# Moving the sum's copy, skip and turn back to the start of each period of a Mamba layer's scan, and re-spreading the projections on TensorE

**Profiler page.** One profiled execution on the slowest core, in us unless ns is written; L12 is line 12 of the kernel. 1 busy time (PEld: TensorE's weight loads), 2 busy tenths in 40 slices (PEclk: granted clock), 3 DMA queues, 4 the chain that ended last, 5 costly groups with the idle time before them and its releaser, 6 DMA issues. The chain is left out here.

```text
span 1763.8 us, 23766 instructions; the slowest of 8 cores (1719.3 to 1763.8 us)
## 1 busy us (share of the span) xinstructions
PE 1501.6 (85%) x7276; PEld 947.3 (54%) x7276; DVE 1488.7 (84%) x1757; ACT 1241.0 (70%) x3011; POOL 1347.9 (76%) x745
## 2 busy tenths in 40 slices
PE   1879878999899989897999889888999676649996
PEld 0345545655556555554566555555565554537763
DVE  5479989888988889989898899899888999884664
ACT  1477897688867887888678878897688767634430
POOL 0079999889978898989888899999898989940100
PEclk9888998888778879999888899998888787779998
DMA  7260136111901163015301351135112730120111
GB/s 231 83 200 24 36 99 196 36 43 46 249 30 42 42 179 110 27 58 168 103 30 67 120 150 37 53 119 165 36 37 68 209 99 19 51 75 17 35 37 41
DMA packets 40750, 152.89 MB, mean 87 GB/s; under 512 B 6613, under 2 KB 6837, under 8 KB 34222
## 3 DMA queue, kind: packets, MB, share of 16 engines
q1 hardware_dynamic: 40046, 148.22, 27.3%
q0 software_dynamic: 576, 3.15, 0.5%
HBM read 113.85 MB, written 35.13 MB: 84 GB/s over the span
## 5 line engine op out<-in xcount | busy, mean ns | idle before, releaser
L1139 POOL TENSOR_TENSOR dbx<-u,bb 128x1024 f32<-128x1024 f32 x384 | 902.7, 2362 | 3.9
L739 ACT ACTIVATE p_da<-dt,neg_a 128x512 f32<-128x512 f32 x768 | 525.4, 688 | 12.8 <-DVE dt L974 3.2
L996 DVE TENSOR_TENSOR_SCAN h<-p_da,state_h,dbx 128x512 f32<-128x512 f32 x384 | 484.7, 1268 | 44.1 <-ACT p_da L739 26.7
L986 DVE TENSOR_TENSOR_SCAN p_da<-p_da,state_v,dbx 128x512 f32<-128x512 f32 x384 | 484.0, 1275 | 5.9 <-issue 3.6
L1150 POOL TENSOR_TENSOR h<-h,cc 128x512 f32<-128x512 f32 x240 | 305.4, 1273 | 124.2 <-ACT state_h L776 99.8
L1321 PEld LDWEIGHTS p_yt<-ident,hc_v 128*128 128x128 f32 x1536 | 214.3, 160 | 135.8 <-issue 97.4
L1321 PE MATMUL p_yt<-ident,hc_v 128*128 128x128 f32 x1536 | 270.3, 309 | 15.3 <-DVE hc_v L1006 15.1
L1234 PE MATMUL p_g<-xs,win 128*128 128x512 f32 x504 | 270.4, 659 | 0.0
L1006 DVE TENSOR_TENSOR hc_v<-cc,p_da 128x512 f32<-128x512 f32 x384 | 251.9, 666 | 2.6 <-PE p_yt L1321 2.4
L1230 PE MATMUL p_g<-xb,cdiag 128*128 128x512 f32 x336 | 185.0, 656 | 0.0
L1321 PE MATMUL p_yt<-ident,h 128*128 128x128 f32 x960 | 172.4, 310 | 0.0
(11 more groups left out here) (180 smaller groups left out, 2001.7 us busy)
## 6 DMA issues: line engine op xcount, KB each, us to landing
bb<-bc_spill SPq DMA_DIRECT2D x32, 1024.0 KB, 15.8
cc<-bc_spill SPq DMA_DIRECT2D x16, 1024.0 KB, 13.1
xc_spill<-xc SPq DMA_DIRECT2D x24, 512.0 KB, 2.7
xj<-xc_spill SPq DMA_DIRECT2D x48, 256.0 KB, 4.2
zj<-z_spill SPq DMA_DIRECT2D x48, 256.0 KB, 2.7
z_spill<-zt SPq DMA_DIRECT2D x22, 512.0 KB, 4.1
cc<-bc_spill SPq DMA_DIRECT2D x8, 768.0 KB, 17.3
xc<-in_x SPq DMA_DIRECT2D x8, 768.0 KB, 16.6
```

Source lines behind the costliest of these rows:

```text
L739: nc.scalar.activation(p_da[ring_at(m, n) % RD][:], dt[:, d % 2, :], ACT.Exp, scale=neg_a[:, d, n:n + 1])\
L986: nc.vector.tensor_tensor_scan(psum, psum, dbx[:, e % RB, :], state_v[:, d, k:k + 1], ALU.mult, ALU.add).then_inc(s_scan, 1)
L996: nc.vector.tensor_tensor_scan(h[:, k, :], psum, dbx[:, e % RB, :], state_h[:, d, k:k + 1], ALU.mult, ALU.add).then_inc(s_scan, 1)
L1139: nc.gpsimd.tensor_tensor(dbx[:, (m * NS + n) % RB:(m * NS + n) % RB + PB, :], both, bb[:, n:n + PB, :], ALU.mult)\
```

**Timings so far.**

| what | value |
|---|---|
| time, median of 3 runs (lowest to highest) | 1752.19 us (1744.67 to 1760.69) |
| profiled execution: its own time, span of its slowest core (core 6) | 1765.63 us, 1763.8 us |
| spans and clocks of the cores | 1719.3 us at 0.940 (core 5) to 1763.8 us at 0.870 (core 6) |
| busy share of the span: TensorE, VectorE, ScalarE, GpSimd | 85%, 84%, 70%, 76% |
| scans, 700 to 1100 us (16 in a period) | 106 + 106, so 13.25 periods of 30.2 us |
| VectorE: scan, product with C, gate | 1.27, 0.67, 0.68 us |
| GpSimd: dt * x * B (8 in a period), product with C (5), clamp, dt * x | 2.36, 1.27, 1.48, 1.27 us |
| ScalarE: copy of the sum | 0.59 us |

**Task.**

```python
# x: (4, 384, 64, 64); L = 4096 tokens of 384
xn = layernorm(gn(x) tokens) * ln_w + ln_b
xb, z = split(xn @ in_proj_w.T)              # 2 x 768
xc = silu(depthwise_conv4(xb) + conv_b)
dt, Bm, Cm = split(xc @ x_proj_w.T)          # 24, 16, 16
dt = softplus(dt @ dt_w.T + dt_b);  A = -exp(A_log)
# for each token t, channel d, state n:
h[d,n] = exp(dt[d] * A[d,n]) * h[d,n] + dt[d] * x[d] * B[n]
y[d]   = sum_n h[d,n] * C[n]
out = ((y + xc * D) * silu(z)) @ out_proj_w.T
x = x + out
# then: x + attention over windows of 64 tokens of gn(x)
```

**Modification.** The products that lag by 2 and 5 slots are no longer added in the first slots of the next period: TensorE adds all of them before the period ends. The next period then opens with the skip (add_skip), the copy of the sum (copy_y) and the turn back, one after the other; before, the copy stood at slot 1 and the turn back at slot 4. The gate moves from scan 5 to scan 3 (the fourth). In five of six periods the dt projection and the first part of softplus stand at slot 4 (before 5), the clamp at 7 (before 10) and the logarithm at 6 (before 7). The turns of the three states that ScalarE multiplies move from slots 8, 10, 13 to 6, 9, 13. The input projection and the convolution are spread over slots 22 to 77 without the first 3 slots of each period; the out projection is spread over slots 5 to 21 of the next chunk, five steps of it already at slots 87 to 94; banks and semaphores follow.

```diff
--- before.py
+++ after.py
@@ -66,22 +66,26 @@
 PB = 2
 RV = 3
-TURN_STATE_AT, TIMES_CT_AT = (8, 10, 13), (8, 12, 14)
+TURN_STATE_AT, TIMES_CT_AT = (6, 9, 13), (6, 9, 13)
 LAG, LAG_V, LAG_G = 3, 2, 5
-OUT_BANK = (1, 1, 0)
-
-
-MEAN_AT, CENTRE_AT, SQUARE_AT = 0, (3, 7, 10), (3, 7, 8)
-VAR_AT, RSTD_AT, NORM_AT, LN_AFFINE_AT = 11, 10, (14, 15, 17), (15, 17, 18)
-OUT_AT, OUT_SLOTS, RESIDUAL_AT = (7, 12, 18), (3, 3, 1), (13, 17, 22)
-IN_AT, IN_SLOTS = (22, 41, 59), (18, 18, 19)
-COPY_LATER, SILU_LATER = 0, (9, 6, 3)
-X_AT, COPY_X_AT, TURN_C_AT, COPY_CT_AT, SCALE_AT = (78, 80, 81), 82, 85, 91, (86, 89, 94)
-
-
-COPY_Y_AT, TURN_AT, GATE_AT = 1, 4, 5
-DT_AT, SOFTPLUS_EXP_AT, SOFTPLUS_CLAMP_AT, SOFTPLUS_LOG_AT, DT_X_AT = 5, 5, 10, 7, 14
+
+
+MEAN_AT, CENTRE_AT, SQUARE_AT = 3, (5, 6, 8), (5, 6, 8)
+VAR_AT, RSTD_AT, NORM_AT, LN_AFFINE_AT = 10, 11, (13, 15, 17), (14, 16, 18)
+OUT_EARLY = (87, 88, 90, 92, 94)
+OUT_AT = ((None,) * len(OUT_EARLY) + (5,), (8, 8, 9, 9, 11, 12), (15, 19, 19, 20, 20, 21))
+RESIDUAL_AT = (7, 14, 23)
+QUIET = 3
+IN_SLOTS = [g for g in range(22, 78) if g % NS >= QUIET]
+SILU_AT = (48, 64, 80)
+X_AT, COPY_X_AT, TURN_C_AT, COPY_CT_AT, SCALE_AT = (78, 79, 83), 84, 86, 91, (86, 89, 94)
+
+
+GATE_AT, PACK_AT = 3, 5
+DT_AT, SOFTPLUS_EXP_AT, SOFTPLUS_CLAMP_AT, SOFTPLUS_LOG_AT = ((n,) * (ND - 1) + (last,) for n, last in
+                                                             ((4, 5), (4, 5), (7, 10), (6, 7)))
+DT_X_AT = 14
 SUM_AFTER = 11
@@ -102,11 +106,6 @@
 SERIES_SCALE, SERIES_MID, SERIES_REST = 3 ** -0.5, -0.75 * 3 ** -0.5, 0.8125
-def out_at(j, t):
-
-    return OUT_AT[j] + OUT_SLOTS[j] * t // ND
-
-
 def steps_of(k):
     return TAPS if 2 <= k % 6 < 4 else NJ
@@ -114,13 +113,13 @@
 def step_at(k, j):
-    third, before = k // 6, sum(steps_of(n) for n in range(k % 6)) + j
-    return IN_AT[third] + IN_SLOTS[third] * before // sum(steps_of(n) for n in range(6))
+    before = sum(steps_of(n) for n in range(k)) + j
+    return IN_SLOTS[len(IN_SLOTS) * before // sum(steps_of(n) for n in range(18))]
 def copy_at(k):
-    return step_at(k, steps_of(k) - 1) + COPY_LATER
+    return step_at(k, steps_of(k) - 1)
...
@@ -342,6 +341,7 @@
         s_yb = sem("yb_done")
         s_gate = sem("gated")
         s_om = sem("out_mm")
+        s_yr = sem("gated_read")
         s_res = sem("residual_done")
         s_stat = sem("stats_done")
         s_lna = sem("ln_act")
...
@@ -639,7 +639,7 @@
                 quad, part = k // 6, k % 6
                 t = 2 * quad + part % 2
-                src = p_g[1 - k % 2]
+                src = p_g[k % 2]
                 act.wait_ge(s_im, q * 18 + k + 1)
                 if part < 2:
                     nc.scalar.activation(xb[:, t % 2, 0:HALO], halo[:, t, :], ACT.Copy).then_inc(s_head, 1)
...
@@ -846,6 +846,7 @@
                 q = i + 1
                 for d in range(ND):
                     after = (i, d + 1) if d < ND - 1 else (q, 0)
+                    copy_y(i, d)
                     for n in range(NS):
                         if n in BY_DVE:
                             keep_state(i, d, n)
@@ -857,13 +858,11 @@
                         refill(m, n + (n > SUM_AFTER) + RD)
                         if n == SUM_AFTER:
                             refill(m, SUM_AFTER + 1 + RD)
-                        if q == NCH and d == 3 and n == COPY_Y_AT:
+                        if q == NCH and d == 3 and n == PACK_AT:
                             pack_heads()
-                        if n == COPY_Y_AT:
-                            copy_y(i, d)
-                        if n == SOFTPLUS_EXP_AT and after[0] < NCH:
+                        if n == SOFTPLUS_EXP_AT[d] and after[0] < NCH:
                             softplus_exp(*after)
-                        if n == SOFTPLUS_LOG_AT and after[0] < NCH:
+                        if n == SOFTPLUS_LOG_AT[d] and after[0] < NCH:
                             softplus_log(*after)
                         g = d * NS + n
                         if g in SCALE_AT and q + 1 < NCH:
@@ -881,8 +880,8 @@
                         for k in range(18):
                             if g == copy_at(k):
                                 copy_in(q, k)
-                            if k % 6 == 5 and g == copy_at(k) + SILU_LATER[k // 6]:
-                                silu(q, k // 6)
+                        if g in SILU_AT:
+                            silu(q, SILU_AT.index(g))
                         if g == COPY_X_AT:
                             copy_xd(q)
                         if g == COPY_CT_AT:
@@ -940,18 +939,20 @@
                 m, e = i * ND + d, (d - 1) % ND
                 dve.wait_ge(s_yb, m + 1 + C_ONE)
                 dve.wait_ge(s_zjl, m * 16 + C_ONE)
-                if d == 1:
-                    dve.wait_ge(s_om, i * NJ + NJ)
+                dve.wait_ge(s_yr, i * ND + d)
                 if i == 0 and d == 1:
                     dve.wait_ge(s_im, 18)
                 nc.vector.tensor_tensor(yg[:, e, :], zj[:], p_yt[(d + 1) % 2][:], ALU.mult).then_inc(s_gate, 1)
             def residual(i, j):
-                dve.wait_ge(s_om, i * NJ + j + 1)
+                if i < NCH and j == NJ - 1:
+                    dve.wait_ge(s_yr, i * ND + ND)
+                else:
+                    dve.wait_ge(s_om, i * (NJ - 1) + j + 1)
                 if j == 0:
                     dve.wait_ge(s_rl, i * 16 + 16)
-                src = p_g[OUT_BANK[j]] if i < NCH else last_out[j]
+                src = p_g[1] if i < NCH else last_out[j]
                 nc.vector.tensor_tensor(back[:, j, :], back[:, j, :], src[:], ALU.add).then_inc(s_res, 1)
             def statistics(i, j):
@@ -1180,7 +1181,7 @@
                             times_c(i, d, n - LAG)
                         if n < LAG and i + d > 0 and n - LAG + NS in BY_POOL:
                             times_c(*((i, d - 1) if d > 0 else (i - 1, ND - 1)), n - LAG + NS)
-                        if n == SOFTPLUS_CLAMP_AT and (d < ND - 1 or i + 1 < NCH):
+                        if n == SOFTPLUS_CLAMP_AT[d] and (d < ND - 1 or i + 1 < NCH):
                             softplus_clamp(*((i, d + 1) if d < ND - 1 else (i + 1, 0)))
                         if n == DT_X_AT and (d < ND - 1 or i + 1 < NCH):
                             dt_x(*((i, d + 1) if d < ND - 1 else (i + 1, 0)))
@@ -1198,11 +1199,13 @@
             pe.sem_inc(s_hgf, NPL)
             pe.sem_inc(s_yb, C_ONE)
             pe.sem_inc(s_om, C_OM)
+            pe.sem_inc(s_yr, C_YR)
             def mean(q):
                 pe.wait_ge(s_lna, q * 11 + 3)
                 pe.wait_ge(s_iev, q * 18)
+                pe.wait_ge(s_ct, q)
                 for j in range(NJ):
                     last = nc.tensor.matmul(p_g[0][:], mean_w[:], xs[:, j, :], start=j == 0, stop=j == NJ - 1)
                 last.then_inc(s_lnm, 1)
@@ -1220,12 +1223,11 @@
                 if j == 0:
                     if k == 0:
                         pe.wait_ge(s_lna, q * 11 + 11)
-                        pe.wait_ge(s_ct, q)
-                    if k >= 2:
+                    elif k == 1:
+                        pe.wait_ge(s_res, q * NJ + NJ)
+                    else:
                         pe.wait_ge(s_iev, q * 18 + k - 1)
-                    else:
-                        pe.wait_ge(s_res, (q - 1) * NJ + k + 2 + NJ)
-                dst = p_g[1 - k % 2][:]
+                dst = p_g[k % 2][:]
                 if 2 <= part < 4:
                     last = nc.tensor.matmul(dst, cdiag[:, t, j, :], xb[:, t % 2, j:j + CH],
                                             start=j == 0, stop=j == TAPS - 1)
@@ -1253,10 +1255,10 @@
             def project_x(q, third):
                 if third == 0:
-                    pe.wait_ge(s_iev, q * 18 + 17 if q else ND - 1)
+                    pe.wait_ge(s_iev, q * 18 + 17 if q else ND)
                 pe.wait_ge(s_si, q * 6 + 2 * third + 1 if q else third + 1)
                 for t in range(third * 2, third * 2 + 2):
-                    last = nc.tensor.matmul(p_g[1][0:64, :], wx[:, t, :], xc[:, t, :], start=t == 0, stop=t == ND - 1)
+                    last = nc.tensor.matmul(p_g[0][0:64, :], wx[:, t, :], xc[:, t, :], start=t == 0, stop=t == ND - 1)
                 if third == 2:
                     last.then_inc(s_xm, 1)
@@ -1272,15 +1274,16 @@
             def out_step(i, j, t):
                 if t == 0 and j == 0:
-                    pe.wait_ge(s_gate, i * ND + 1 + C_ONE)
-                    pe.wait_ge(s_ct, i + 1)
-                elif t == 0 and j == 1:
-                    pe.wait_ge(s_res, i * NJ + 1 + NJ)
+                    pe.wait_ge(s_iev, i * 18 + 18)
                 elif t == 0:
-                    pe.wait_ge(s_lnd, min(i * 6 + 12, NCH * 6))
-                last = nc.tensor.matmul(p_g[OUT_BANK[j]][:], wout[:, t, j, :], yg[:, t, :],
+                    pe.wait_ge(s_res, i * NJ + j + NJ)
+                if j == 0:
+                    pe.wait_ge(s_gate, (i - 1) * ND + t + 2 + C_ONE)
```

(38 more changed lines are left out.)

**Effect.** Change in run time: +4.2%.

The changed kernel took 1832.25 us (median of 10 runs, 1826.9 to 1861.62), the kernel before 1762.77 us (median of 10 runs beside it). The ratio is 1.042, 95% interval 1.038 to 1.047: slower by 4%, 70 us. The forecast was 1722 us, at most 1768. In some executions the cores of a die show a lower granted clock and take longer; the ratios, and all times and differences from here on, are those of the undisturbed executions, whose medians are 1831.0 us for the changed kernel and 1758.0 us for the kernel before, 73 us apart.

The account below looks back on a forecast made before the run. No engine alone bounds the 30.2 us period; VectorE, GpSimd and TensorE are near 90% busy. Of at most 72 us, less than half was taken for TensorE's waits: 30 us, giving 1722 us, 8 times in 10 between 1682 and 1768.

Parts of the forecast that it names:

- The limit: GpSimd's own work is 28.0 us a period, so no order of the work can go below that.
- The gate's wait: VectorE's avoidable wait for the turn back, 1.5 us a period, should nearly vanish; at most 72 us gained.
- the direct turn: At a period's start, the turn back is ready some 5 to 6 us after the last product; the gate stands behind 6.4 us.
- the 30 us that was forecast: Gain left after TensorE's waits: about 0.6 us a period, less than half of the 72 us limit.
- TensorE's idle time: At each period's end TensorE waits for the last product with nothing to fill in, perhaps 1 us.
- The strongest way to a slower kernel: TensorE falls behind after each turn, projections come late: 0.6 us more a period, 1781 us; slower by over 1% had 0.19.
- No computation is removed or added: Whole kernel: the change leaves the amount of computation as it was.

Follow-up runs that it names:

- the mended kernel: Changed kernel with the clamp back at slot 10, residual additions at slots 12 and 16, and out projection steps moved: 1709.1 us, 0.976 of the kernel before.

**Why the prediction was wrong.**

**The outcome.** The change made the kernel 4.2% slower (1762.77 to 1832.25 us) because it also moved two small instructions to slots where their inputs are not ready yet, on engines that run in order: softplus's clamp on GpSimd from slot 10 to slot 7, and the first residual addition on VectorE from slot 13 to slot 7. The runs with one thing put back are compared with medians of 1758.0 us for the kernel before and 1831.0 us for the changed kernel, 73 us apart. With the clamp alone put back to slot 10 the changed kernel took 1759.6 us; with the first two residual additions moved to slots 12 and 16 as well, and the out projection's steps with them, 1709.1 us. So in that order the clamp cost 71 us and the residual 51 us, and what remains of the change gains 49 us: 71 + 51 - 49 = 73 us. In the other order the residual's share is 20 us and the clamp's 102 us, as the two losses overlap.

**The limit was right.** The prediction put GpSimd's own work at 28.0 us a period as the floor. With the clamp and the residual additions put right, four of the six periods of a chunk took 28.0 to 28.8 us.

**The gate's wait vanished, as forecast.** The prediction read 1.5 us a period of VectorE waiting for the turn back, 72 us in all, and took the direct turn to be ready before the gate. On the slowest core this wait went from 79.8 us to 3.4 us. The first row is of the kernel before, the second of the changed one (total us, times, longest):

```profile
DVE yg L947 <- PE p_yt L1337: 79.8, 38, 5.1
```

```profile
DVE yg L945 <- PE p_yt L1340: 3.4, 4, 2.6
```

With the two misplaced instructions put right the gain was 49 us, between 27 and 59 us by the interval, so the 30 us that was forecast lies inside it. This mechanism was right. How much it gives differs from core to core. In the kernel before the gate waited 79.8 us on the core with a clock of 0.870 and 38.6 us on one with 0.940. On that second core the scan layer's periods took 1417.7 us, and 1390.9 us on the same core of the mended kernel, at 0.927: a gain of 27 us. That the rest of the change, the spread of the projections above all, has no part in the gain was not tested by a run of its own.

**TensorE's idle time was overrated.** The prediction took off more than half of the gain because TensorE would wait at each end of a period for the last product, perhaps 1 us. It does: its idle time before the additions of VectorE's products went from 15.3 to 105.3 us, and was 88.0 us with the other two causes removed. Of these, 60 and 43 us lie around the turn of a period (from 3.5 us before to 4.5 us after its first scan), 1.3 and 0.9 us a period, so the size was about right; the rest lies inside the periods. What it cost was overrated. On the two cores of like clock the gate's wait fell by 38 us and the periods by 27 us, so that all other waits together gave back 11 us. The strongest way to a slower kernel was named on this engine too, and that was the wrong engine.

**The step that failed.** "No computation is removed or added" stood in the prediction, and its sum had TensorE's wait as the only price; the moved clamp and the moved residual addition were put at nothing, without a look at their inputs. They measured 71 and 51 us. The diff moved the clamp by three slots, and the prediction never asked what GpSimd waits for there. Its input comes from a chain: gate, dt projection on TensorE, then three steps on ScalarE. The timeline of the kernel before had it at hand (start, duration, engine and line), in the very turn of periods from which the gate was priced: the gate started at 907.04 and the exponential (ScalarE L690) at 910.85:

```profile
906.24 2.36 POOL L1139 TENSOR_TENSOR dbx<-u,bb 128x1024 f32<-128x1024 f32 x1
...
907.04 0.69 DVE L947 TENSOR_TENSOR yg<-zj,p_yt 128x512 f32<-128x512 f32 x1 [1.78 <-PE p_yt L1337]
...
910.15 2.37 POOL L1139 TENSOR_TENSOR dbx<-u,bb 128x1024 f32<-128x1024 f32 x1
...
910.85 0.63 ACT L690 ACTIVATE yt_s<-yt_s 128x512 f32<-128x512 f32 x1
...
912.60 1.49 POOL L1158 TENSOR_SCALAR sp_small<-yt_s 128x512 f32<-128x512 f32 x1
```

Here the clamp at slot 10 started at 912.60 without any wait, 1.1 us after the exponential had ended. At slot 7 it stands ahead of the product for states 8 and 9, which GpSimd began at 906.24, 5.2 us before the exponential had ended. There was no slack of three slots to give. The earlier gate gives back part of it, but the clamp's place was moved further than its input. On average over chunks 1 to 6, on the slowest cores, the gate moved from 11.4 to 6.1 us after the period's first scan, and the end of the exponential only from 15.4 to 12.0 us, while GpSimd had been ready for that product at 11.1 us. In one period of the changed kernel GpSimd stood still for 1.48 us until the exponential was there, ran the clamp for 1.48 us and only then the product, and the scan of state 8 on VectorE began 3.60 us late. In all 30 periods after the first of each of these chunks that scan began 0.09 us after the product had ended. A clamp at slot 7 in the kernel before, with nothing else touched, cost 185 us.

The Trainium skill, page "Trainium Architecture — The Big Picture", section "Inside one NeuronCore", says that each engine has its own instruction stream and that engines meet only at semaphores. The trace agrees: the 1.48 us clamp held back a product on the same engine that had nothing to do with it, and the scan of state 8, on another engine, began 3.60 us late.

**The load was not looked at.** The second miss is of the same kind: the first residual addition, moved from slot 13 to slot 7 of a chunk's first period, now stands ahead of its input's arrival. The residual's input is loaded into space that the last chunk's activations leave only at the end of the chunk, and behind the big loads of B and C. In the changed kernel it took 17.1 us from issue to landing:

```profile
cc<-bc_spill SPq DMA_DIRECT2D x1, 1024.0 KB, 16.6
xc<-in_x SPq DMA_DIRECT2D x1, 768.0 KB, 17.1
xj<-xc_spill SPq DMA_DIRECT2D x1, 256.0 KB, 15.7
```

These are issues between 860 and 890 us: what is loaded, KB, us to landing. Before the change the load took about as long (median over the program 16.6 us, 14.7 us after the change), but the addition stood at slot 13, some 24 us after the chunk's first scan, and found it landed. At slot 7 VectorE waited 40.0 us over 7 chunks and TensorE, whose next steps hang on the addition, 72.5 us. With the addition moved to slot 12 that wait was gone. The Trainium skill, page "DMA: Bandwidth & Descriptors", section "Queues, rings and completion order", says that each DMA engine consumes the descriptors of a ring in order. The trace fits this in that even a load of 256 KB took 15.7 us there, against a median of 4.4 us over the program. That the loads ahead of it are the cause was not tested by a run of its own.

**What stays open.** With the residual additions moved alone, the changed kernel took 1811.4 us, 20 us less and not the 50 to 65 that were expected. The trace shows a reason in the chunks' first periods: the wait before the scan of state 8, hidden until then by the longer one, came up (11 us over six chunks, where the changed kernel had none). How far the two losses overlap is known only to the accuracy of that one execution. Nor does a run separate the clamp's wait from its own 1.48 us ahead of the product: at slot 7 it would hold the product back by these even if its input were there.

**What to carry to other kernels.**

When a schedule is shifted, check each moved instruction, however small, against the arrival of its input, and count what stands behind it on the same engine: a 1.5 us clamp three slots too early cost 71 us here, an addition ahead of its load another 51 us. Read the slack from the trace of before: a clamp that starts 1.1 us after its input has no room to move up unless its input moves up as much. And idle time on an engine is no cost by itself: ahead of the additions of VectorE's products TensorE's rose by 73 us (15.3 to 88.0) while the kernel became 49 us faster.

**What the runs showed that was not expected.**

- A wait's label can name the wrong engine. The wait ahead of the scan of state 8 was mostly put down to ScalarE's exp in the changed kernel and to "issue" in the kernel before with only the clamp moved to slot 7. In the timelines of both GpSimd's product ended 0.09 us before the scan began, in nearly every period, and with the clamp put back the wait fell from 95.0 to 13.7 us.
- With the turn direct and the clamp and the residual additions put right, the cores' spans in the profiled execution lay between 1692.7 and 1705.5 us, 13 us apart at clocks of 0.922 to 0.929. In the kernel before they lay 45 us apart, at clocks of 0.870 to 0.940, the slowest core at the lowest clock. What sets the clock was not tested.
